# Tiles of two dense attention heads worked head by head, each head in a PSUM bank of its own

**Profiler page.** The page is one execution under the profiler, slowest core; times in us unless marked ns, Lnnn a source line. Parts: engine busy times, 40 slices in busy tenths (PEclk is TensorE's granted clock), DMA queues, the critical chain, the costliest instruction groups (busy, mean ns, idle before and its releaser), DMA issues.

```text
span 4311.2 us, 54314 instructions
## 1 busy us (share of the span) xinstructions
PE 2969.2 (69%) x16742; PEld 1764.4 (41%) x16742; DVE 2650.5 (61%) x12757; ACT 1436.7 (33%) x3607; POOL 2794.4 (65%) x2916
## 2 busy tenths in 40 slices
PE   5366577776767777776776777677676767767824
PEld 3134344343434434353443434444353444434413
DVE  4758466575856657576565757656575765757412
ACT  2122233332424333242333424233332423334403
POOL 0276776757677676757767576776767667676670
PEclk8568576676857768586776868677686867768855
DMA  2022222222222222222222222222122222212210
GB/s 76 18 59 82 59 77 65 60 75 58 82 59 74 67 58 76 59 82 58 72 69 58 76 59 80 61 73 68 53 82 59 81 59 67 66 53 82 71 53 6
DMA packets 123562, 279.34 MB, mean 65 GB/s; under 512 B 53676, under 2 KB 55724, under 8 KB 122886
## 3 DMA queue, kind: packets, MB, share of 16 engines
q0 software_dynamic: 93184, 191.03, 16.0%
q1 hardware_dynamic: 30086, 84.84, 6.1%
HBM read 274.68 MB, written 0.99 MB: 64 GB/s over the span
## 4 chain that ended last, share of the span: by engine, by line
DVE 26%; PE 22%; ACT 7%; issue 3%; POOL 2%; DMA 0%; DVEq 0%; POOLq 0%
PE psum L1366 3%; DVE lw L574 2%; POOL rowbuf L1072 2%; DVE kvn L580 2%; DVE qT L1139 2%; DVE cr L810 1%; PE psum L1034 1%; DVE kT L1139 1%; PE psum L396 1%; PE psum L435 1%; DVE y L380 1%; PE psum L1356 1%; DVE prT L1173 1%; DVE stat L368 1%; DVE i L758 1%
## 5 line engine op out<-in xcount | busy, mean ns | idle before, releaser
L1072 POOL DMA_INDIRECT rowbuf<-table,idxT x2912 | 2794.2, 960 | 1419.0 <-issue 881.5
L1356 PE MATMUL psum<-ranks,half_sb 128*128 128x484 f16 x512 | 206.8, 404 | 249.3 <-DVE kT L1139 126.3
L1139 DVE SCALAR_TENSOR_TENSOR qT<-psum,actT 128x484 f32<-128x484 f32 x256 | 167.3, 653 | 195.8 <-ACT actT L945 195.6
L1099 PE MATMUL psum<-rowbuf,wmain 128*32 128x128 f32 x4608 | 226.7, 359 | 80.4 <-DMA rowbuf<-table,idxT 74.3
L1366 PE MATMUL psum<-qT,ring 128*128 128x242 f32 x1024 | 281.5, 401 | 0.0
L1366 PE MATMUL psum<-kT,ring 128*128 128x242 f32 x1024 | 274.3, 393 | 0.0
L998 PE MATMUL psum<-latt,yT 64*121 64x512 f32 x512 | 235.7, 910 | 50.3 <-DVE lw L574 50.3
L945 ACT ACTIVATE sm<-psum 128x484 f32<-128x484 f32 x256 | 147.8, 577 | 265.7 <-PE psum L1352 265.7
L1366 PEld LDWEIGHTS psum<-qT,ring 128*128 128x128 f32 x1024 | 222.4, 217 | 21.3 <-issue 3.4
L386 ACT ACTIVATE std<-mv,eps 121x2 f32<-121x2 f32 x176 | 52.0, 296 | 530.7 <-DVE mv L371 529.7
L1356 PEld LDWEIGHTS psum<-ranks,half_sb 128*128 128x128 f16 x512 | 50.7, 99 | 434.8 <-DVE qT L1139 244.8
(11 more groups left out here) (355 smaller groups left out, 6472.8 us busy)
## 6 DMA issues: line engine op xcount, KB each, us to landing
ring<-blocks SPq DMA_DIRECT2D x128, 512.0 KB
rowbuf<-table,idxT POOLq DMA_INDIRECT x2912
xwin<-x SPq DMA_DIRECT2D x32, 272.2 KB
xT_sb<-xT SPq DMA_DIRECT2D x32, 62.5 KB
const_sb<-const SPq DMA_DIRECT2D x1, 1227.0 KB
half_sb<-half SPq DMA_DIRECT2D x1, 1182.0 KB, 23.3
rowbuf<-lattice SPq DMA_DIRECT2D x1, 1024.0 KB, 21.1
out<-h SPq DMA_DIRECT2D x16, 60.5 KB
```

Source lines behind the costliest of these rows:

```text
L1072: pool.indirect_dma_start(rowbuf[:, n % SLOTS, i], None, table, bass.IndirectOffsetOnAxis(ap=idxT[b % 2][:, at:at + 1], axis=0))\
L1099: last = nc.tensor.matmul(ps[7][32 * g:32 * g + 32, 0:128], weights_of(b, u * GROUP + i), rowbuf[:, (b * UNITS + u) % SLOTS, i], start=a == 0,
L1139: nc.vector.scalar_tensor_tensor(masked[j % 2], ps[5][:, 0:DENSE * T], 64.0, expd[j % 2], ALU.is_gt, ALU.mult)\
L1356: nc.tensor.matmul(ps[5][:, 0:DENSE * T], half_of("sel", 128 * j), ranks[:], start=True, stop=True)\
```

**Starting point.**

| | before |
|---|---|
| time, median of 3 runs (us) | 4314.66 (4312.89 to 4316.1) |
| profiled execution: time, span (us) | 4313.05, 4311.2 |
| mean granted TensorE clock | 0.714 |
| TensorE matmul busy (us) | 2969.2 (69%) |
| VectorE busy (us) | 2650.5 (61%) |
| ScalarE busy (us) | 1436.7 (33%) |
| GpSimd busy (us) | 2794.4 (65%) |

**Reference program.**

```python
    def _L2_ffn_ref(x, Wq_pk, pk_keys, Wq, keys_table, values_table, Wo):
        DIM = 64
        HEADS = 8
        NUM_KEYS = 64
        NUM_KV = NUM_KEYS ** 2
        ...
            scores, idx = jax.lax.top_k(sim, PK_TOPK)
            ...
            final_scores, pk_idx = jax.lax.top_k(score, FINAL_TOPK)
            final_indices = jnp.take_along_axis(index, pk_idx, axis=-1)
            final_scores = jax.nn.softmax(final_scores, axis=-1)
        ...
        k = jnp.einsum('bnhk,bnhkd->bnhd', kv_scores, keys_table[ind])
        v = jnp.einsum('bnhk,bnhkd->bnhd', kv_scores, values_table[ind])
        sim = jnp.einsum('bihd,bjhd->bhij', q, k)
        ...
        out = jnp.einsum('bhij,bjhd->bhid', attn, v)
```

**Modification.** Each dense head gets its own bank (4 for the first, 5 for the second), with the scores in columns 0 to 241 and the ranks in columns 242 to 483. Matmuls, exponentials and masked products are made for one head, with 242 columns, twice as many of each. A head's ranks and scores of the next tile wait for that head's masked product of the tile before; the semaphore of the ranks is gone, and the matmuls with the tile's rows follow head by head.

```diff
@@ -941,8 +940,10 @@
         def dense_scalar(act, seen, b, steps):
 
             for j in steps if seen.dense else ():
-                act.wait_ge(s_d_score, seen(s_d_score))
-                nc.scalar.activation(expd[j % 2], ps[4][:, 0:DENSE * T], ACT.Exp, scale=1.0 / SCALE).then_inc(s_d_exp, 1)
+                for h in range(DENSE):
+                    act.wait_ge(s_d_score, seen(s_d_score))
+                    nc.scalar.activation(expd[j % 2][:, h * T:h * T + T], ps[4 + h][:, 0:T], ACT.Exp, scale=1.0 / SCALE)\
+                        .then_inc(s_d_exp, 1)
 
         def front_tensor(pe, seen, b):
             if b:
@@ -1134,10 +1135,11 @@
                 nc.vector.reciprocal(rinv2[:], rsum2[:]).then_inc(s_m_rinv, 1)
             elif item not in (2, 4) and seen.dense:
                 j = 8 * p + item - (1 if item > 2 else 0) - (1 if item > 4 else 0)
-                dve.wait_ge(s_d_exp, seen(s_d_exp))
-                dve.wait_ge(s_d_rank, seen(s_d_rank))
-                nc.vector.scalar_tensor_tensor(masked[j % 2], ps[5][:, 0:DENSE * T], 64.0, expd[j % 2], ALU.is_gt, ALU.mult)\
-                    .then_inc(s_d_masked, 1)
+                for h in range(DENSE):
+                    own = slice(h * T, h * T + T)
+                    dve.wait_ge(s_d_exp, seen(s_d_exp))
+                    nc.vector.scalar_tensor_tensor(masked[j % 2][:, own], ps[4 + h][:, T:2 * T], 64.0, expd[j % 2][:, own],
+                                                   ALU.is_gt, ALU.mult).then_inc(s_d_masked, 1)
 
         def point_vector(dve, seen):
 
...
                 if j == 0:
                     pe.wait_ge(s_ranks, b + 1)
                     pe.wait_ge(s_score_lo, b + 1)
-                if n:
-                    pe.wait_ge(s_d_exp, n)
-                nc.tensor.matmul(ps[4][:, 0:DENSE * T], half_of("sel", 128 * j), score_hi[:], start=True, stop=False)
-                nc.tensor.matmul(ps[4][:, 0:DENSE * T], half_of("sel", 128 * j), score_lo[:], start=False, stop=True)\
-                    .then_inc(s_d_score, 1)
-                if n:
-                    pe.wait_ge(s_d_masked, n)
-                nc.tensor.matmul(ps[5][:, 0:DENSE * T], half_of("sel", 128 * j), ranks[:], start=True, stop=True)\
-                    .then_inc(s_d_rank, 1)
-                if j:
-                    entries_tensor(pe, n - 1)
-
-        def entries_tensor(pe, n):
+                for h in range(DENSE):
+                    bank, own = ps[4 + h], slice(h * T, h * T + T)
+                    if n:
+                        pe.wait_ge(s_d_masked, DENSE * (n - 1) + h + 1)
+                    nc.tensor.matmul(bank[:, T:2 * T], half_of("sel", 128 * j), ranks[:, own], start=True, stop=True)
+                    nc.tensor.matmul(bank[:, 0:T], half_of("sel", 128 * j), score_hi[:, own], start=True, stop=False)
+                    nc.tensor.matmul(bank[:, 0:T], half_of("sel", 128 * j), score_lo[:, own], start=False, stop=True)\
+                        .then_inc(s_d_score, 1)
+                    if j:
+                        entries_tensor(pe, n - 1, h)
+
+        def entries_tensor(pe, n, h):
             j, load = n % TILES, n // LOAD
-            if n % LOAD == 0:
+            if n % LOAD == 0 and h == 0:
                 pe.wait_ge(loaded[load % RING], 16 * (load // RING + 1))
-            for h in range(DENSE):
-                last = nc.tensor.matmul(ps[6][:, h * T:h * T + T], ring[:, load % RING, n % LOAD, h], masked[j % 2][:, h * T:h * T + T],
-                                        start=j == 0 and h == 0, stop=j == TILES - 1, skip_group_check=True)
-            last.then_inc(s_d_summed, 1)
+            last = nc.tensor.matmul(ps[6][:, h * T:h * T + T], ring[:, load % RING, n % LOAD, h], masked[j % 2][:, h * T:h * T + T],
+                                    start=j == 0 and h == 0, stop=j == TILES - 1, skip_group_check=True)
+            if h == DENSE - 1:
+                last.then_inc(s_d_summed, 1)
 
         def dense_end_tensor(pe, seen, b):
             if not seen.dense:
                 return
             n = b * TILES + TILES - 1
-            pe.wait_ge(s_d_masked, n + 1)
-            entries_tensor(pe, n)
-            pe.wait_ge(s_d_exp, n + 1)
+            for h in range(DENSE):
+                pe.wait_ge(s_d_masked, DENSE * n + h + 1)
+                entries_tensor(pe, n, h)
             for h in range(DENSE):
                 for t in range(2):
                     at = h * T + t * P
```

More of the change, by code:

```diff
@@ L250, in tower @@
         s_d_score = sem("d_score")
-        s_d_rank = sem("d_rank")
         s_d_exp = sem("d_exp")
```

**Estimate beforehand.** The prediction took VectorE to set the pace around the change, busy 27.41 of 30 us during the picks. Its terms, 31 - 22 + 20, gave about +29 us, so 4343 us, range 4300 to 4395.

**Effect.** Slower: a run takes 1.4% more time than it did.

The changed kernel takes 4374.49 us (median of 4 runs, 4369.21 to 4382.8) against 4315.38 us before: 1.014 times as long, 95% interval 1.012 to 1.0159, so 59 us slower, clear of the noise, though less than 2%. The profiled execution took 4369.21 us.

What follows compares the result with a forecast made beforehand.

Steps and rivals of the forecast that it cites:

- The fixed cost of a second product: Masked products on VectorE: two 242-column halves cost 0.06 us more for each of 512 tiles, 31 us, nearly all on the path.
- First products wait less: VectorE's waits for an exponential: the first half is ready sooner, 0.2 us for each of 112 waits, 22 us back.
- The second exponential runs under the first product: Within a tile, the second head's exponential was to run during VectorE's first masked product; no time was added for it.
- Lost look-ahead: Shared head banks: next tile's scores, exponential and product follow the last product; picks hide most, leaving an estimated 20 us.

**Why the direction was right and the size wrong.**

The kernel became 59 us slower, about twice the 29 us that were forecast. The main cause is a wait that the forecast set to zero. TensorE issues the first head's row matmuls (the tile's rows times the masked product) between the scores of the two heads, so a tile's second exponential comes 0.73 us after its first, and VectorE, which is the full engine there, waits for it ahead of its second product. Moving the row matmuls behind both heads, in kernels without the expert matmuls of the second layer, took 40.7 us off (4310.20 to 4269.51 us); in their two profiles VectorE's stretches around the products (from its last instruction ahead of them to its first behind) are 36 us shorter. Without that wait little of the slowdown is left there: in the complete kernel with the row matmuls moved, these stretches are 11 us longer than before, not 52. So most of the direction, too, came from a wait that the forecast did not have. This share is from the profiles alone: that kernel's time stayed 46 us over before, mainly by another stage (below), and the kernel before was not run without that stage.

Point by point:

- *The fixed cost of a second product, 31 us: right.* Two products of 242 columns hold VectorE 0.317 us each where nothing is waited for, against 0.569 us for one of 484. That is 65 ns more for each of 512 tiles, 33 us. With the product alone split, the kernel took 41 us longer; a part of that, though, was the expert stage of the second layer, which ran more often at the low clock. The Trainium skill, Perfetto Trace Analysis, section Optimizing Scalar/DVE Operations, gives an overhead of about 125 ns for each VectorE operation on PSUM; the trace shows 65 ns for this one, and the measurement decides. The Trainium skill, VectorE: DVE Perf Modes, section Rules for kernel authors, advises to keep the number of operations low rather than that of semaphores; on the operations the trace agrees, with 33 us for 512 more.
- *First products wait less, 22 us back: right in sign, too small.* The idle time ahead of a tile's first product fell from 210 to 158 us, 52 us. Part of it is only moved: what VectorE waits for at a second product it need not wait for at a later first one. With the row matmuls moved behind both heads it was 181 us, 28 us back, near the forecast. The forecast took 0.2 us at each of the 112 waits of one buffer; with the 30 waits of the other it would have had 28 us.
- *"The second exponential runs under the first product": this is the step that failed.* It holds where the exponentials come back to back, as with the row matmuls moved: they start about 0.31 us apart, the products 0.317. It does not hold in the change's order. Between the heads lie two passes of fp32 row matmuls, and the second head's three matmuls follow behind them. In 203 of 512 tiles the second product is late, 74 us in all. With the row matmuls moved, 6 us. In the kernel before with exponential and product split but the banks and the order left, 2 us. Some 24 of the 74 us are only moved from the first products (52 back instead of 28), so the wait costs about 41 net. It may need the lost look-ahead as well as the order: the change's order with the look-ahead kept was not tried.
- *Lost look-ahead, 20 us: the mechanism is real, but hardly any such cost is seen when the heads are worked separately and the row matmuls stand behind both.* With one product for both heads over the two banks, so that a tile is again the unit, it shows: waits for exponentials of 296.8 us instead of 208.0, and a kernel that took 4429.22 us, 112 us over before; a part can be that two exponentials take longer than one. Head by head with the row matmuls moved, VectorE idles 184 us ahead of the products, less than before: while VectorE takes one head's product, TensorE and ScalarE prepare the other's. The stretches around the products are then 11 us longer than before, against 7 with exponential and product split and the look-ahead kept, so about 4 us in place of the 20.

The terms as they were measured: 33 for the second instruction, less 52 at first products, plus 74 at second ones, makes 55 us, near the 52 by which the stretches around the products grew; 4 us lie elsewhere, and the profiled spans differ by 56. The forecast had 31, less 22, plus 0, plus 20. The range (4300 to 4395 us) held the time, partly by luck: the missing 74 us were in part offset by 30 us too little taken off at first products and by 20 us put down for look-ahead.

One measured time misleads. With the row matmuls moved in the complete kernel, the time fell by only 11 us, which seemed to acquit them. In that profile VectorE's waits in the expert stage had grown from 80.7 to 105.0 us, with the same work: 12 of 16 turns had it at the low clock instead of 3. Only the pair of kernels without that stage showed the 41 us in the time too. Each of these counts is from one profiled execution. The kernel before with the product alone split, whose TensorE order is that of before, has 12 slow turns as well, so the low clock there does not need the moved order; what sets it was not tried.

**What to carry to other kernels.**

When work is split so that one half hides the other's wait, look for what the feeding engine does between the two halves: in-order work there sets the distance of the halves, and on the full engine each half waits for its own feed. Put that work behind both halves before the split is judged. When a repair shows in the stretch that it mends but not in the time, follow the other stretches of the same engine for what took it back.

**What was not expected of the hardware.**

The expert stage, 12 matmul records, takes 6.8 us in one turn, at a mean granted clock of 0.72, and 9.1 us in another, at 0.53. In the six profiles that have the stage every turn is of one of the two kinds, 6.3 to 7.1 us or 9.0 to 9.4 us. In the first kind the clock rises from its low level (1.2 GHz) to the high one (2.4 GHz) 2.8 to 4.5 us after the stage's start; in the second only 8.5 us after it or later. Over 16 turns that moved VectorE's waits in that stage between 76 us (kernel before) and 105 us (row matmuls moved), more than some of the effects measured here. The times of the kernel before with exponential and product split spread from 4324.18 to 4354.12 us; that this stage does it is likely but not shown, since only the fastest execution was profiled.

A second masked product that waits for nothing starts about 80 ns before the end of the first (402 ns long, 317 ns from start to start). Behind a wait that overlap is gone, so a short wait costs more than its idle time: 57 us of idling at second products came with 74 us of delay.
